# A spectral last layer: mixing constant from a table, halves packed in rows 0 to 47 and 64 to 111, a convolution split around the transforms

## The edit

The mixing constant is no longer a product. VectorE makes a table u1 = (PA * b0 + PB * b1) * e11 once, from the two phase tables, and adds it to each block; e11 is loaded into all 128 rows. The two halves of the transforms' intermediate results, which took 48 rows and zeros below, now lie in rows 0 to 47 and 64 to 111, so that one product takes both; the first products are split in two and their results copied in two. Copies into G0 run flat over whole images, and their wrong edge columns are zeroed behind them. The first convolution's second image is computed behind the inverse products. ScalarE issues the stores of P2 and F, and the output is stored block by block as it comes.

```diff
@@ l3_gates
+            sp.wait_ge(s_zero, 1)
             for i in range(3):
+                lo, hi = max(0, 1 - i), L - max(0, i - 1)
                 for b in range(B):
-                    sp.dma_start(G0[C3 * i:C3 * i + C3, b, 1:1 + H, lo + 1 - i:hi + 1 - i],
-                                 by_image(XG[0:C3, b, :])[:, :, lo:hi]).then_inc(s_spread, 16)
+                    sp.dma_start(G0[C3 * i:C3 * i + C3, b, :, :].rearrange("c h w -> c (h w)")[:, W + lo:W + hi],
+                                 XG[0:C3, b, lo + i - 1:hi + i - 1]).then_inc(s_spread, 16)
...
+            pool.wait_ge(s_spread, 96)
             pool.memset(G0[0:C3, :, 1:1 + H, 0:1], 0.0).then_inc(s_zero, 1)
...
@@ l3_forward
+            sp.dma_start(e11[:, :, :], a["e11"].to_broadcast([128, H * H]).rearrange("p (j k) -> p j k", k=H)
+                         ).then_inc(s_in, 16)
...
-        N0, N1 = 5, 2
+        N0, N1 = 10, 5
+        JC = [(j, min(j + 5, HW2)) for j in range(0, HW2, 5)]
+        OFF = (0, 64)
...
-                    mm = pe.matmul(ps[0:W, o:o + 2 * H], xh[:, 0, c, :], ef2[:, :], start=True, stop=True)
+                    for g, r in enumerate(OFF):
+                        mm = pe.matmul(ps[r:r + W, o:o + H], xh[:, 0, c, :], ef2[:, H * g:H * g + H],
+                                       start=True, stop=True)
...
-            for i, (lo, hi) in enumerate(FCH):
+            for i, (lo, hi) in enumerate(JC):
...
-                        mm = pe.matmul(ps[BC * q:BC * q + BC, o:o + H], A1[:, :, :, j].rearrange("p b c -> p (b c)"),
-                                       ef[:, :], start=True, stop=True)
+                        mm = pe.matmul(ps[BC * q:BC * q + BC, o:o + 2 * H],
+                                       A1[:, :, :, j].rearrange("p b c -> p (b c)"), ef[:, :], start=True, stop=True)
...
-                        for s in range(2):
-                            mm = pe.matmul(ps[BC * q:BC * q + BC, o:o + UH],
-                                           A2[:, :, :, s, u].rearrange("p b c -> p (b c)"),
-                                           fw[:, s, UH * q:UH * q + UH], start=(s == 0), stop=(s == 1))
+                        mm = pe.matmul(ps[BC * q:BC * q + BC, o:o + UH], A2[:, :, :, u].rearrange("p b c -> p (b c)"),
+                                       fw[:, UH * q:UH * q + UH], start=True, stop=True)
...
                     pe.matmul(ps[:, bank(q, n)], w.rearrange("p q b o -> p (q b o)"),
-                              Z[:, lo:hi, :].rearrange("p j k -> p (j k)"), start=True, stop=False)
-                    pe.matmul(ps[:, bank(q, n)], b[:, :, :].rearrange("p q n -> p (q n)"), e11[:, lo * H:hi * H],
-                              start=False, stop=True).then_inc(s_mm, 1)
+                              Z[:, lo:hi, :].rearrange("p j k -> p (j k)"), start=True, stop=True).then_inc(s_mm, 1)
...
+            step(dve.tensor_scalar(bwc[0:BC, 1:2], bwc[0:BC, 1:2], -1.0, None, ALU.mult))
+            step(dve.tensor_scalar(u1[:, :, :], PA[:, :, :], bwc[:, 0:1], None, ALU.mult))
+            step(dve.scalar_tensor_tensor(u1[:, :, :], PB[:, :, :], bwc[:, 1:2], u1[:, :, :], ALU.mult, ALU.add))
+            step(dve.tensor_tensor(u1[:, :, :], u1[:, :, :], e11[:, :, :], ALU.mult))
...
+                step(dve.tensor_tensor(v1[:, s, 0:n], v1[:, s, 0:n], v2[:, s, 0:n], ALU.add))
...
@@ l3_inverse
+            conv0(0)
             pe.wait_ge(s_V, 16 * 2 * B)
...
+            conv0(1)
+            pe.wait_ge(s_ea, evac_count(q_c - 1))
             pe.wait_ge(s_cat, 16 * B * (2 + len(K2)))
...
+                act.wait_ge(s_root, g + 1)
+                act.dma_start(d["o"][0, :, lo:hi, :], P2[:, lo:hi, :]).then_inc(s_pst[g], 16)
...
+                act.wait_ge(s_ea, evac_count(q_2 + i))
+                act.dma_start(d["o"][1, :, 2 * lo:2 * hi, :], F[:, 2 * lo:2 * hi, :]).then_inc(s_fst[i], 16)
+            conv0(1)
...
+            for n in range(B * NC):
+                b, c = divmod(n, NC)
+                sp.wait_ge(s_x, n + 1)
+                sp.dma_start(out[b].rearrange("c h w -> c (h w)")[:, c * CH:(c + 1) * CH],
+                             X[:, b, c * CH:(c + 1) * CH]).then_inc(s_out, 16)
```

More of the change, by code:

```diff
@@ L1507, with l3_gates @@
 FCH = [(j, min(j + FJ, H)) for j in range(0, H, FJ)]
-def l3_gates(nc, a, ps, st, wg, ws, bws, bw, w0g, cs, d, XG, G0, tr):
+def l3_gates(nc, a, ps, st, wg, ws, w0g, cs, d, XG, G0, tr):
     with ExitStack() as ctx:
@@ L1532, in l3_gates @@
         s_tr, s_zero, s_pad, s_spread = map(sem, "tr zero pad spread".split())
-        NIN = 8
+        NIN = 7
         NTR = 4
@@ L1542, in _ @@
             for dst, src in ((w1[:, :], "w1"), (b1[:, :], "b1"), (w2[:, :], "w2"), (b2[:, :], "b2"),
-                             (wt[:, :, :], "wt"), (w0[:, :, :, :], "w0"), (lv[:, :], "lv"),
-                             (bw[:, :, :], "bw")):
+                             (wt[:, :, :], "wt"), (w0[:, :, :, :], "w0"), (lv[:, :], "lv")):
                 sp.dma_start(dst, a[src]).then_inc(s_in, 16)
@@ L1567, in _ @@
             pool.wait_ge(s_zero, 1)
+            pool.memset(tr["A1"][:, :, :, :], 0.0).then_inc(s_pad, 1)
+            pool.memset(tr["A2"][:, :, :, :], 0.0).then_inc(s_pad, 1)
+            pool.wait_ge(s_pad, 2)
+            pool.wait_ge(s_spread, 96)
             pool.memset(G0[0:C3, :, 1:1 + H, 0:1], 0.0).then_inc(s_zero, 1)
@@ L1571, in _ @@
             pool.wait_ge(s_zero, 3)
-            pool.memset(tr["A1"][:, :, :, :], 0.0).then_inc(s_pad, 1)
-            pool.memset(tr["A2"][:, :, :, :, :], 0.0).then_inc(s_pad, 1)
-            pool.wait_ge(s_pad, 2)
         @block.tensor
@@ L1630, in _ @@
             dve.wait_ge(s_in, 16 * NIN)
-            step(dve.tensor_scalar(bws[:, 0, :], bw[:, 1, :], -1.0, None, ALU.mult))
-            step(dve.tensor_scalar(bws[:, 1, :], bw[:, 0, :], 1.0, None, ALU.mult))
             dve.wait_ge(s_als, 1)
@@ L1653, in _, with l3_forward @@
             dve.wait_ge(s_cs, 1)
-def l3_forward(nc, a, ps, wg, ws, bws, bw, cs, d, tr):
+def l3_forward(nc, a, ps, wg, ws, cs, d, tr):
     with ExitStack() as ctx:
@@ L1663, in l3_forward @@
         xh, ef2, fh2, ef, fw, A1, A2 = (tr[n] for n in ("xh", "ef2", "fh2", "ef", "fw", "A1", "A2"))
-        e11 = sb("e11", [1, H * H])
-        bw1 = sb("bw1", [128, 1])
+        e11 = sb("e11", [128, H, H])
+        bw1, bwc = sb("bw1", [128, 1]), sb("bwc", [128, 2])
         csz = sb("csz", [128, 2, H])
@@ L1674, in l3_forward @@
         block = ctx.enter_context(nc.Block())
-        N0, N1 = 5, 2
+        HW2 = H // 2
+        N0, N1 = 10, 5
         R0 = [(c, min(c + N0, C3)) for c in range(0, C3, N0)]
         R1 = [(c, min(c + N1, C3)) for c in range(0, C3, N1)]
+        JC = [(j, min(j + 5, HW2)) for j in range(0, HW2, 5)]
+        OFF = (0, 64)
         MU = 20
@@ L1684, in l3_forward @@
         q_c0 = q_r1 + len(R1)
-        q_c1 = q_c0 + nf
+        q_c1 = q_c0 + len(JC)
         q_fr = q_c1 + len(MX)
@@ L1707, in _ @@
             sp.dma_start(d["M"], Mz[:, :, :]).then_inc(s_mst, 16)
-            sp.wait_ge(s_in, 32)
+            sp.wait_ge(s_in, 48)
             sp.wait_ge(s_vst, 16 * nf)
@@ L1726, in _ @@
                 for c in range(lo, hi):
-                    o = (q_r1 + i) % 8 * BANK + (c - lo) * 4 * H
-                    mm = pe.matmul(ps[0:W, o:o + 4 * H], xh[:, 1, c, :], fh2[:, :], start=True, stop=True)
+                    o = (q_r1 + i) % 8 * BANK + (c - lo) * 2 * H
+                    for g, r in enumerate(OFF):
+                        mm = pe.matmul(ps[r:r + W, o:o + 2 * H], xh[:, 1, c, :], fh2[:, 2 * H * g:2 * H * g + 2 * H],
+                                       start=True, stop=True)
                 mm.then_inc(s_mm, 1)
             pe.wait_ge(s_ea, evac_count(q_r1 - 1))
-            for i, (lo, hi) in enumerate(FCH):
+            for i, (lo, hi) in enumerate(JC):
                 free(q_c0 + i)
                 for j in range(lo, hi):
-                    o = (q_c0 + i) % 8 * BANK + (j - lo) * H
+                    o = (q_c0 + i) % 8 * BANK + (j - lo) * 2 * H
                     for q in range(2):
-                        mm = pe.matmul(ps[BC * q:BC * q + BC, o:o + H], A1[:, :, :, j].rearrange("p b c -> p (b c)"),
-                                       ef[:, :], start=True, stop=True)
+                        mm = pe.matmul(ps[BC * q:BC * q + BC, o:o + 2 * H],
+                                       A1[:, :, :, j].rearrange("p b c -> p (b c)"), ef[:, :], start=True, stop=True)
                 mm.then_inc(s_mm, 1)
@@ L1744, in _ @@
                     for q in range(2):
-                        for s in range(2):
-                            mm = pe.matmul(ps[BC * q:BC * q + BC, o:o + UH],
-                                           A2[:, :, :, s, u].rearrange("p b c -> p (b c)"),
-                                           fw[:, s, UH * q:UH * q + UH], start=(s == 0), stop=(s == 1))
```

(121 more changed lines are left out.)

6 lines of the change are left out of this document (2 added, 4 removed).

## The program it belongs to

```python
def _L3_conv_ref(x, ...):            # x: the normalised input
    x_0, x_05, x_1 = x[:, :32], x[:, 32:64], x[:, 64:]
    x_0 = _group_conv(x_0, conv0_w[None] * Y0[..., None, None], conv0_b, 1)       # 3x3
    Fre = _frft2d(x_05, _frft_mat(H, alpha), _frft_mat(W, alpha))
    Mix = jnp.concatenate([Fre.real, Fre.imag], axis=1)
    Mix = _group_conv(Mix, conv05_w[None] * Y[..., None, None], conv05_b, 0)      # 1x1
    Fre_out = jax.lax.complex(Mix[:, :C1], Mix[:, C1:])
    IFRFT = jnp.abs(_frft2d(Fre_out, _frft_mat(H, -alpha), _frft_mat(W, -alpha))) / (H * W)
    fre = jnp.fft.rfft2(x_1)
    mix = jnp.concatenate([fre.real, fre.imag], axis=1)
    mix = _group_conv(mix, conv1_w[None] * Y1[..., None, None], conv1_b, 0)       # 1x1
    x_1 = jnp.fft.irfft2(jax.lax.complex(mix[:, :C0], mix[:, C0:]), s=(H, W))
    out = jnp.concatenate([x_0, IFRFT, x_1], axis=1)
    return conv2d(out, conv2_w, pad=1) + conv2_b                                  # 3x3, 96 to 96
x = x + _L3_conv_ref(_gn(x), ...)
```

## The kernel as it stood

| stretch, us | what | length, us | TensorE busy, us | VectorE busy, us | clock |
|---|---|---|---|---|---|
| 3003.0 to 3032.3 | gates, copies into xh and G0 | 29.30 | 5.70 | 7.06 | 0.50 |
| 3050.5 to 3061.5 | C0 | 11.00 | 11.00 | 2.63 | 0.87 |
| 3071.5 to 3085.0 | second half of C1 | 13.50 | 13.50 | 0.00 | 0.50 |
| 3085.0 to 3121.6 | FR, mixing | 36.60 | 36.60 | 8.45 | 0.50 |
| 3157.0 to 3179.1 | inverse products | 22.10 | 22.03 | 5.96 | 1.00 |
| 3179.1 to 3209.4 | loads into cat | 30.30 | 0.01 | 0.00 | 0.54 |
| 3209.4 to 3240.0 | final convolution, first part | 30.60 | 30.60 | 2.45 | 0.90 |

### Its profile

One profiled execution on the slowest core, in us unless ns is written; L12 is line 12 of the kernel. 1 busy time (PEld: TensorE's weight loads), 2 busy tenths in 40 slices (PEclk: granted clock), 3 DMA queues, 4 the chain that ended last, 5 costly groups with the idle time before them and its releaser, 6 DMA issues. The chain is left out here.

```text
span 3291.6 us, 24792 instructions
## 1 busy us (share of the span) xinstructions
PE 2159.3 (66%) x7226; PEld 1034.3 (31%) x7226; DVE 2659.7 (81%) x2092; ACT 1607.6 (49%) x2295; POOL 2126.9 (65%) x1113
## 2 busy tenths in 40 slices
PE   3454366666666666666666666488409897893958
PEld 1221123222332323323232333232105453452634
DVE  7677699999999999999999999668846566896200
ACT  4454477677767766777677677135300000641120
POOL 4166699999999999999999999107230000791000
PEclk8776699999999999999999999766759898896679
DMA  1176443344344333443444343500058885004050
GB/s 43 50 206 224 148 127 117 115 124 127 110 128 127 123 110 122 128 125 112 124 127 121 111 125 112 202 0 0 0 160 316 274 311 173 22 8 62 15 65 22
DMA packets 161258, 388.16 MB, mean 118 GB/s; under 512 B 60577, under 2 KB 70441, under 8 KB 147945
## 3 DMA queue, kind: packets, MB, share of 16 engines
q1 hardware_dynamic: 155400, 368.37, 36.8%
q10 hardware_dynamic: 5730, 18.29, 1.6%
HBM read 311.61 MB, written 61.61 MB: 113 GB/s over the span
## 5 line engine op out<-in xcount | busy, mean ns | idle before, releaser
L811 POOL TENSOR_TENSOR l0c_r<-l0c_r,l0c_v 128x768 f32<-128x768 f32 x576 | 1040.1, 1821 | 23.9 <-DVE l0c_r L774 22.8
L839 ACT ACTIVATE ps<-l0c_dlt,l0c_na 128x512 f32<-128x512 f32 (+1 forms) x1152 | 626.0, 575 | 517.0 <-DVE l0c_h L800 492.7
L820 POOL TENSOR_TENSOR l0c_hcp<-l0c_cb,l0c_h 128x768 f32<-128x768 f32 x384 | 698.7, 1820 | 0.7 <-DVE l0c_h L800 0.6
L800 DVE TENSOR_TENSOR_SCAN l0c_h<-ps,l0c_h,l0c_r 128x768 f32<-128x768 f32 x384 | 693.2, 1805 | 5.0 <-issue 5.0
L864 ACT ACTIVATE l0c_r<-l0c_S,l0c_floor,l0c_na 128x768 f32<-128x768 f32 x576 | 583.5, 1014 | 14.2 <-ACT l0c_y L832 14.2
L737 PE MATMUL ps<-l0c_hcp,net_ident 128*128 128x512 f32 (+1 forms) x1536 | 582.3, 502 | 9.0 <-ACT l0c_y L832 6.0
L704 PE MATMUL ps<-l0c_Bp,l0c_sel 96*128 96x512 bf16 (+1 forms) x1152 | 294.1, 338 | 439.9 <-DVE l0c_hcv L781 258.2
L774 DVE SCALAR_TENSOR_TENSOR l0c_r<-l0c_r,ps 128x768 f32<-128x768 f32 x576 | 533.1, 925 | 6.8 <-PE ps L704 4.1
L737 PEld LDWEIGHTS ps<-l0c_hcp,net_ident 128*128 128x128 f32 x1536 | 269.7, 196 | 256.1 <-issue 199.4
L1297 PE MATMUL ps<-l_prod,l_wa 128*96 128x384 f32 (+1 forms) x888 | 291.3, 492 | 86.9 <-DVE l_prod L1281 86.9
L800 DVE TENSOR_TENSOR_SCAN l0c_h<-ps,l0c_r 128x768 f32<-128x768 f32 x192 | 334.9, 1744 | 0.0
(11 more groups left out here) (270 smaller groups left out, 2610.9 us busy)
## 6 DMA issues: line engine op xcount, KB each, us to landing
l0c_cb<-cf SPq DMA_DIRECT2D x768, 192.0 KB, 3.4
l_other<-po SPq DMA_DIRECT2D x72, 1152.0 KB, 5.1
dlt<-l0s_dl SPq DMA_DIRECT2D x36, 384.0 KB, 3.5
v<-l0s_vv SPq DMA_DIRECT2D x36, 384.0 KB, 2.3
l0c_dlt<-dlt SPq DMA_DIRECT2D x36, 384.0 KB, 3.9
l0c_v<-v SPq DMA_DIRECT2D x36, 384.0 KB, 4.6
y<-l0c_y ACTq DMA_DIRECT2D x36, 384.0 KB, 3.1
l0n_yk<-y SPq DMA_DIRECT2D x9, 1152.0 KB, 8.4
```

Of the source, the lines that this page charges most:

```text
L800: dve.tensor_tensor_scan(h[:, n, :], da[j % 2], r[:, j % NR, :], init, ALU.mult, ALU.add).then_inc(s_scan, 1)
L811: pool.tensor_tensor(r[:, j % NR, :], r[:, j % NR, :], v[:, (j // N) % 2, :], ALU.mult).then_inc(s_w, 1)
L820: pool.tensor_tensor(hcp[:, p % NHP, :], cb[:, p % NCB, :], h[:, e % N, :], ALU.mult).then_inc(s_hp, 1)
L839: act.activation(da[e % 2][:, part], dlt[:, i, part], ACT.Exp, scale=na[:, i, n:n + 1]).then_inc(done, 1)
```

## Expected

The last layer was taken as a chain of four stretches (29, 98, 79, 82 us), the other 3,000 us untouched. Savings 4 + 39 + 11.5 + 16 + 3 + 4.5 = 78 us gave 3208 us, range 3195 to 3226.

## Timing with the edit

Change in run time: -2.4%.

The changed kernel takes 3208.57 us (median of four runs, 3206.82 to 3211.71) against 3288.31 us before in the same session; the ratio is 0.9758, with a 95% interval of 0.9741 to 0.9775. That is 79.7 us less. The profiled execution took 3206.82 us, its span is 3205.0 us.

The account below looks back on a forecast made before the run.

Parts of the forecast that it names:

- The halved second step of the real transform: Forward stretch: 384 passes of 25 columns take 23.57 us, set by weight changes; half as many save 11.8 us.
- The first transforms: Forward stretch, on TensorE: they save about 3 us more, beside the 11.8 us from halving the passes.
- The constant's product: Forward stretch, mixing: each of ten products costs two fp32 products, 1.96 us for the constant alone; 19 us goes.
- VectorE takes over the path: Forward stretch: phases, Z and table end at 42 us, five blocks at 55 us, store and barrier at 59 us.
- the forward term: Forward stretch of 98.4 us, transforms and mixing: ends at 59 us with VectorE setting the path, saving 39 us.
- Half of the first convolution ahead of the products: Inverse stretch: of 26.47 us on TensorE half stays, in about 15 us at the low starting clock; 11.5 us saved.
- The gap: After the inverse products, TensorE idle 30.3 us: ScalarE's stores overlap the loads, half a convolution fits in; 16 us saved.
- the loads into cat: Behind the inverse products: the last loads need about 14 us, beside about 12 us for the convolution's other half.
- The final convolution at a full clock from the start: Last convolution: starts on a busy engine, clock 1.0 instead of 0.90 in its first 30.6 us; 3 us saved.
- The copies into G0: Gates stretch, 29.3 us: flat copies need few descriptors but still move 1.7 MB behind xh's transposes; 4 us saved.
- The output, stored block by block: Behind the last product: 8.6 us become one chunk's store; 4.5 us saved.
- The way to a slower kernel that I named: Last layer: added VectorE work and doubled 48-column products at half clock, loads of cat hitting stores; 3296 us, chance slower 0.01.

## Afterwards

### Why the total came out, and which steps did not

The main cause: 48.7 of the 80.6 us that the last layer lost came from the forward stretch, 98.5 to 49.8 us, and there from two things of like size: packing the halves, which cut TensorE's transforms from 52.6 to 27.2 us, and taking out the constant's one-row products, which had held the granted clock at 0.50. Undoing the packing alone made that stretch 71.1 us and the kernel 3230.1 us; putting the constant's product back alone made it 71.9 us and 3229.58 us; the changed kernel takes 3208.57 us.

- The halved second step of the real transform. Forecast 11.8 us from half the passes at about 61 ns; it went from 23.57 to 10.97 us, 12.6 us less. This step was right. That columns do not set the time of a pass shows in the kernel before: C0's passes of 48 columns took 57 ns each (10.87 us for 190), those of 25 columns 61 ns. That the change of weights does was not tried.
- The first transforms, "about 3 us more". This term, which had no row beside it, was mis-sized: first products and C0 went from 29.1 to 16.3 us, 12.8 us less, 4.9 us of it from C0 and 7.9 us from the first products. Split into two halves, these would save nothing if they ran one after the other. But they are written to rows 0 to 47 and 64 to 111 in turn and run at the same time: 64 of 96 columns took 5.47 us in turn and 10.4 us in two long runs of one half each, both at a granted clock of 1.00. The Trainium skill, TensorEngine Tiling (Array Packing), section Key Properties, says that different tiles can load weights and multiply in parallel; the 5.47 against 10.4 us agree.
- The constant's product, "that half, 19 us, goes". The size was near, its undoing cost 22.1 us of the stretch, but the reason was wrong. The price was read as ten products of 1.96 us that go. But the constant's products had one row, and with them in turn TensorE was busy 36.70 of 36.70 us at a granted clock of 0.50. With the same twenty products, the constant's from 128 rows, the clock rose to 0.99, they took 18.0 us, and the kernel took 3210.16 us. The table was not needed to win this time; getting rid of the single row was. That the remaining products fall from 1.97 to 0.97 us was not forecast.
- VectorE takes over the path. Right: it is busy for 44.41 of 45.21 us from its first phase to its last block. But its table ends 33.6 us into it instead of 42, because Z never has to be waited for, and the stretch ends at 49.8 us instead of 59. This is the overlap of the point above, and nearly all that the forward term missed: 48.7 us against 39.
- Half of the first convolution ahead of the products: 14.8 us against the 15 forecast, 11.7 us saved against 11.5. Right, and with the whole convolution ahead again the kernel took 13.3 us more.
- The gap. Forecast 16 us, measured 10.7. The term that failed is the loads into cat: I had them done 14 us behind the products, and they set the start of the final convolution after 19.7 us. That it is not the convolution half moved there was shown by taking it out: the gap stayed, at 21.5 us. Most of what was saved from 30.4 us came from the stores: with the convolution as before and ScalarE issuing them, the gap is 8.9 us shorter. The loads themselves ran at about 40 GB/s at the end, and why they took longer than forecast stays open.
- The final convolution at a full clock from the start, 3 us. It gained 0.8: TensorE idles 7.9 us ahead of it, the granted clock falls to 0.51 there, and the first 30.3 us run at 0.92 where the first 30.6 us ran at 0.90. This failed with the step before it.
- The copies into G0: 2.6 us against 4. Handing over six flat copies still took 7.94 us, where the old ones took 10.82. The packets of that time fell from 9636 (3015 to 3033 us before) to 3211 (3009 to 3024 us after), but the bytes, those of xh included, stayed, 2.38 and 2.32 MB. What holds the copies up now was not tried.
- The output, stored block by block: 6.1 us against 4.5, since only 3.1 us are left behind the last product.

So that 78 us forecast and 79.7 measured agree this closely is in part luck: the forecast had 9.7 us too little in the forward stretch and 8.9 us too much in the gap, the final convolution and the copies; the output and the convolution's head gave 1.8 us more than forecast. The way to a slower kernel that I named, VectorE and the split 48-column products at the half clock with loads and stores in collision, had its parts: the 48-column products ran at granted clocks of 0.50 (3023.8 to 3026.0 us) and 0.54 (to 3028.7 us), and the gap was 5.7 us longer than the loads' forecast. Yet those products took 5.11 us against 8.21 us before.

### What to carry to other kernels

Read the granted clock beside the busy time: a TensorE that is busy throughout at 0.50 may owe that to products with one row in turn with the others; giving them 128 rows, or taking them off TensorE, halved the time of their neighbours here. Products that use half the columns of the array (their results lie in rows 0 to 47 or 64 to 111) are worth alternating between the halves in program order. Work that fills a gap costs nothing only as long as something else sets the gap's length; look which wait ends it before and after.

### What the runs showed of the hardware that I had not expected

- A stretch of 36.7 us in which TensorE was busy without a break kept the half clock (1.2 of 2.4 GHz) to its end when every second product had one row, and one of 18.0 us with 128 rows rose to 0.99. The Trainium skill, TensorE: Matmul & The Clock Gate, Part 1, says that a monitor sets the gate by how busy the engine has been. If busy is read as the busy time of a trace, the 36.7 us do not agree with it, and the measurement decides.
- While products of 25 columns ran, the granted clock fell from 1.00 to 0.50 with TensorE busy 2.00 of 2.00 us in each of three stretches in a row (clocks 1.00, 0.89 and 0.50). The passes kept their rate, 41, 41 and 40 in 2 us; what came behind them paid, as the first mixing product still took 1.74 us. What lets the clock fall there was not tried.
- Half-wide products in turn took 85 ns each (5.47 us for 64), in long runs of one half 163 ns (10.4 us), in runs of five 113 ns (7.2 us), so part of the overlap survives a short run.
- The loads into cat slow down towards their end: their queue moved 0.30 MB from 3108 to 3112 us and 0.15 MB from 3124 to 3128 us. The stretches of the kernel after, first that in which V is loaded, then three in which the last loads into cat run:

```profile
3073.50:3088.40 14.90, 14.80 (x37) 4.62 (x38) 0.00 (x0) 2.86 (x5) 0.57 (x2) 0.79 1.27 133
...
3116.00:3120.00 4.00, 4.00 (x13) 1.32 (x12) 0.00 (x0) 1.24 (x3) 0.00 (x0) 1.00 0.77 40
3120.00:3124.00 4.00, 1.80 (x6) 0.44 (x4) 0.00 (x0) 1.04 (x2) 0.00 (x0) 1.00 0.77 41
3124.00:3128.00 4.00, 0.00 (x0) 0.00 (x0) 0.00 (x0) 0.00 (x0) 0.00 (x0) 0.51 0.71 38
```

The loads of V and those into cat both move runs of 192 bytes. In the first stretch 133 GB/s are reached, M's loads and the tables included; the last ones into cat, which fill eight channels each, reach 38 to 41. Why was not tried.
